# Attention and a routed feed-forward on one core: routing steps kept in their PSUM bank, the last batch routed as two units, the last output by quarters

### Which function is being tuned?

```python
h = layernorm(x)
q, k, v = h @ w_q, h @ w_k, h @ w_v            # 16 heads, 64 wide
x = x + h + softmax(q @ k.T / 8) @ v @ w_o
h = layernorm(x); xf = h.reshape(4096, 128)
probs = softmax(xf @ Wr)                       # 8 experts
eidx, p_tok = argmax(probs), max(probs)
rank = cumsum(onehot(eidx), axis=0) - onehot(eidx)   # order within the expert
keep = rank < 512
ye = relu(xe @ W1[e]) @ W2[e] * p_tok          # xe: the kept tokens of expert e
x = x + h + scatter(ye)
```

### What does the change do?

At the start, the low parts of the first keys are taken by GpSimd from copies that ScalarE makes, two projections of pair 1 move from ahead of pair 0 into its first oct, and the first transposition of maxima and the maxima of visit 4 move ahead of the projections of V. Sixteen matmuls without a use stand ahead of the first transposition, and forty after the last count of ranks.

In the routing, logits, comparisons and ranks stay in the PSUM bank in which the logits were made; counts of earlier units come from per-unit `totals` that TensorE multiplies with ones; the bank is given back only when the one-hot (or the slot) is done. The last batch is two units of four tiles.

At the end, TensorE takes the sums of four key tiles of the last half itself (two before) and its output is made in four quarters; the inverse roots move from GpSimd to VectorE; the last expert's four output tiles have banks and signals of their own. The residual of each batch but the last is stored inside the pairs.

```diff
-        LAST_BY_PE = 2
+        LAST_BY_PE = 4
+        ROUTED = [(b, 0, QT) for b in range(B - 1)] + [(B - 1, g * HT, HT) for g in range(2)]
+        def sums_bank(j, h):
+            return lent_qk if (j, h) == (LAST, 0) else ps_s[2]
+        last_banks = [lent_out, lent_max, ps_s[1], ps_s[0]]
+        def down_bank(e, st):
+            if e == E - 1:
+                return [lent_out, lent_max, ps_s[2], lent_turn][st][:, 0:P]
+            return [ps_z, lent_out][e % 2][:, st * P:(st + 1) * P]
...
# sync, in pair
+                if j > HP and j % HP == 1:
+                    store_residual(j // HP - 1)
...
# gpsimd
+            for g in range(2):
+                pool.wait_ge(first_copied, g + 1)
...
+                    pool.tensor_tensor(first_rest_k[r, c], first_keys[r, c], keysA[0][p][r, c].bitcast(F32),
+                                       ALU.subtract).then_inc(first_key_low, 1)
...
-            inverse_root(2 * B - 1)
-            number_rows(B - 1)
-            scatter(B - 1, range(QT))
+            for g in range(2):
+                scatter(B - 1 + g, range(g * HT, (g + 1) * HT))
...
# scalar, after the pairs
-            for g in range(2):
-                second_norm(B - 1, g)
-            for g in range(2):
-                copy_h2T(B - 1, g)
-            for g in range(2):
-                copy_sums(B - 1, g)
+            second_norm(B - 1, 0)
+            copy_h2T(B - 1, 0)
+            copy_sums(B - 1, 0)
+            split_high_w1(range(E // 2))
+            second_norm(B - 1, 1)
             shares(B - 1)
+            copy_h2T(B - 1, 1)
+            copy_sums(B - 1, 1)
+            shares(B)
+            split_high_w1(range(E // 2, E))
...
# vector
+            def choose(u, bank):
...
+                then(dve.tensor_reduce(top, made, AX_X, ALU.max))
+                dve.tensor_tensor(ex[:, t, :], made, wide(top, nt), ALU.subtract).then_inc(shifted, 1)
+                then(dve.tensor_tensor(same, made, wide(top, nt), ALU.is_equal))
+                then(dve.scalar_tensor_tensor(out=marked, in0=same, scalar=-float(E), in1=iota_e[:, 0:nt, :],
+                                              op0=ALU.mult, op1=ALU.add))
+                then(dve.tensor_reduce(first_e, marked, AX_X, ALU.min))
+                dve.tensor_tensor(hot_of(u).rearrange("p (t e) -> p t e", e=E), marked, wide(first_e, nt),
+                                  ALU.is_equal).then_inc(onehot_ready, 1)
...
+            def find_slots(u, bank):
...
+                then(dve.tensor_tensor(kept, made, hot_of(u).rearrange("p (t e) -> p t e", e=E), ALU.mult))
+                then(dve.tensor_reduce(rank, kept, AX_X, ALU.add))
                 dve.tensor_scalar(past, rank, float(CAP), float(E * CAP), ALU.is_ge, ALU.mult)
...
+                dve.scalar_tensor_tensor(out=scatter_at[:, t], in0=past, scalar=float(E * CAP), in1=slot,
+                                         op0=ALU.add, op1=ALU.add).then_inc(ranks_read, 1)
...
# vector, after the pairs
             scale_z(LAST, 0)
-            add_out(LAST, 0, B - 1, lent_out)
-            for quarter in range(4):
-                recip(LAST, 1, quarter)
-            scale_z(LAST, 1)
-            add_out(LAST, 1, B - 1, lent_qk)
-            for g in range(2):
-                second_moments(B - 1, g)
+            add_out(LAST, 0, B - 1, lent_max)
+            dve.wait_ge(wo_added, 2 * PAIRS - 1)
+            find_moments(2 * B - 1, B - 1, 0)
+            last_root(0)
+            scale_last(0)
+            scale_last(1)
+            add_last(0)
+            scale_last(2)
+            add_last(1)
+            scale_last(3)
+            add_last(2)
+            then(add_last(3))
...
+            last_root(1)
+            choose(B - 1, lent_turn)
+            add_totals(B - 1)
+            find_slots(B - 1, lent_turn)
+            find_shares(B - 1)
+            choose(B, lent_qk)
+            find_slots(B, lent_qk)
+            find_shares(B)
...
# tensor, in pair
                         if c is not None and oct == 2:
-                            pe.wait_ge(logits_copied, c + 1)
+                            pe.wait_ge(onehot_ready, c + 1)
...
+                    if last and oct == 3:
+                        project_out(LAST, 1, 0, lent_max)
                     values(j, par, oct)
...
# tensor, at the start
+            spin(16)
...
+            turn_max(0, 0, lent_max)
             project_qk(1, 1, 0, 0)
+            pe.wait_ge(first_cast, 8)
+            pe.wait_ge(c_copied, 1)
+            max_scores(4, 0, 1, 0)
             project_v(0, 0, 0, 0, ps_s[2])
             project_v(0, 0, 1, 0, ps_z)
-            turn_max(0, 0, lent_max)
-            project_qk(1, 1, 1, 0)
-            pe.wait_ge(first_cast, 8)
-            pe.wait_ge(qk_low, 2)
-            pe.wait_ge(c_copied, 1)
-            max_scores(4, 0, 1, 0)
             max_scores(5, 0, 1, 1)
...
# tensor, after the pairs
-            project_out(LAST, 1, 0, lent_out)
             softmax_sums(LAST, 1, LAST_BY_PE)
-            project_out(LAST, 1, 1, lent_qk)
-
-            pe.wait_ge(wo_added, 2 * PAIRS)
-            for g in range(2):
-                turn_h2(B - 1, g)
-            make_logits(B - 1)
-            count_ranks(B - 1)
+            turn_h2(B - 1, 0)
+            project_last(0)
+            make_logits(B - 1, lent_turn)
+            for quarter in range(1, 4):
+                project_last(quarter)
+            pe.wait_ge(last_added, 3)
+            turn_h2(B - 1, 1)
+            count_ranks(B - 1, lent_turn)
+            make_logits(B, lent_qk)
+            count_ranks(B, lent_qk)
+            spin(40)
```

More of the change, by code:

```diff
@@ L269, in routed, with part_of, hot_of, steps_of @@
             return b if odd == 0 and 0 <= b < B - 1 else None
+        ROUTED = [(b, 0, QT) for b in range(B - 1)] + [(B - 1, g * HT, HT) for g in range(2)]
+        def part_of(u):
+            b, t0, nt = ROUTED[u]
+            return slice(b * QT + t0, b * QT + t0 + nt)
+        def hot_of(u):
+            t = part_of(u)
+            return hot_b[:, t.start * E:t.stop * E]
+        def steps_of(u, bank):
+            nt = ROUTED[u][2]
+            return [bank[:, k * QT * E:(k * QT + nt) * E].rearrange("p (t e) -> p t e", e=E) for k in range(3)]
         def known(j, *which):
@@ L381, in _ @@
                              w_2.rearrange("e (c p) d -> c p e d", p=P)[c]).then_inc(w2_loaded, 16)
[L383 to L386, removed]
+            store_residual(B - 1)
             for b in range(B):
@@ L449, in number_rows, with scatter @@
                           channel_multiplier=1).then_inc(row_numbers, 1)
-            def scatter(b, tiles):
+            def scatter(u, tiles):
+                b, t0, nt = ROUTED[u]
                 pool.wait_ge(row_numbers, b + 1)
-                pool.wait_ge(index_ready, b + 1)
-                pool.wait_ge(sum_copied, 2 * b + 2)
+                pool.wait_ge(index_ready, u + 1)
+                pool.wait_ge(sum_copied, 2 * b + (t0 + nt) // HT)
                 for t in tiles:
@@ L498, in pair @@
                             number_rows(routed(j, "b"))
+                        if known(j, LAST) and (h, kt) == (0, 3):
+                            number_rows(B - 1)
                         if routed(j, "d") is not None and h == 1 and kt % 2 == 1:
@@ L638, in pair @@
                         copy_z(j, 0)
-                    if oct == 3:
+                    if oct == 3 and not last:
                         copy_sums_out(j, 0)
@@ L642, in pair @@
                         unit(j, oct, k)
-                    if oct < 2 and not last:
+                    if known(j, 0) and oct == 0:
+                        cast_qk(1, 1, 1)
+                    elif oct < 2 and not last:
                         cast_qk(j + 1, nxt, 2 + oct)
@@ L650, in pair @@
                         copy_v(j + 1, nxt, oct // 2, lent_out)
+                    if known(j, 0) and oct == 0:
+                        cast_qk(1, 1, 2)
                     if oct == 1:
@@ L681, in _ @@
             cast_first(3, first_q[0], queriesA, first_half)
+            for g in range(2):
+                act.activation(first_keys[:, g * HALF:(g + 1) * HALF], first_k[g], ACT.Copy).then_inc(first_copied, 1)
+            copy_max(0, 0, lent_max)
             cast_first(4, first_q[1], queriesA, second_half)
@@ L749, in first_moments, with inverse_root @@
                 find_moments(b, b, g)
[L751 to L754, removed]
+            def inverse_root(n, c):
+                v, y, t = (roots[:, n, k, c] for k in range(3))
+                dve.wait_ge(moments_ready, 2 * n + -(-c.stop // HT))
+                then(dve.tensor_scalar(v, moments[:, n, c, 1], EPS, None, ALU.add))
                 then(dve.tensor_scalar(y.bitcast(I32), v.bitcast(I32), -0.5, float(0x5F3759DF), ALU.mult, ALU.add))
@@ L768, in _ @@
                 first_moments(0, g)
[L769 removed]
+            inverse_root(0, slice(0, QT))
             for g in range(2):
@@ L774, in _, with wide @@
```

(89 more changed lines are left out.)

196 lines of the change are left out of this document (101 added, 95 removed).

### What did one profiled run look like?

One profiled execution on the slowest core, in us unless ns is written; L12 is line 12 of the kernel. 1 busy time (PEld: TensorE's weight loads), 2 busy tenths in 40 slices (PEclk: granted clock), 3 DMA queues, 4 the chain that ended last, 5 costly groups with the idle time before them and its releaser, 6 DMA issues.

```text
span 1588.8 us, 21747 instructions
## 1 busy us (share of the span) xinstructions
PE 1499.3 (94%) x7396; PEld 868.9 (55%) x7396; DVE 1079.7 (68%) x1319; ACT 817.1 (51%) x1597; POOL 1192.9 (75%) x679
## 2 busy tenths in 40 slices
PE   4999999999999999999999999999998989998295
PEld 2555555555555555555555555555565556554175
DVE  6577766677666777666776667777777786774232
ACT  2556555555555555555555555555654546453221
POOL 1798877787877878787777778788777978787324
PEclk8999999999999999999999999999999999999598
DMA  4333343433233333323322333333331333314230
GB/s 115 80 82 84 96 107 91 110 87 69 63 71 81 84 83 84 83 68 84 71 63 62 74 82 84 84 84 81 70 76 36 98 84 95 77 36 118 88 114 32
DMA packets 114510, 128.38 MB, mean 81 GB/s; under 512 B 40490, under 2 KB 65583, under 8 KB 114400
## 3 DMA queue, kind: packets, MB, share of 16 engines
q1 hardware_dynamic: 107488, 116.62, 30.9%
q0 software_dynamic: 2560, 6.14, 1.1%
q10 hardware_dynamic: 4352, 4.23, 0.8%
HBM read 18.91 MB, written 12.65 MB: 20 GB/s over the span
## 4 chain that ended last, share of the span: by engine, by line
PE 87%; DVE 5%; POOL 4%; issue 1%; DMA 1%; ACT 1%; another core or an unknown queue 0%; SPq 0%; POOLq 0%; DVEq 0%; ACTq 0%
PE ps_w L1089 26%; PE ps_w L1075 16%; PE ps_w L1076 14%; PE ps_m L1033 10%; PE ps_m L1107 3%; PE ps_m L1015 3%; PE ps_w L1099 3%; POOL acc L482 3%; PE ps_m L1006 2%; PE ps_m L1007 2%; PE ps_m L1008 2%; DVE mxw L842 2%; PE ps_w L1286 1%; POOL tokens_by_slot L457 1%; PE ps_m L1286 1%
## 5 line engine op out<-in xcount | busy, mean ns | idle before, releaser
L482 POOL TENSOR_TENSOR acc<-acc,ring 128x1024 f32<-128x1024 f32 x382 | 907.5, 2376 | 160.2 <-ACT ring L627 118.1
L842 DVE TENSOR_REDUCE mxw<-ps_m 128x1 f32<-128x1024 f32 x508 | 598.1, 1219 | 345.9 <-PE ps_m L1033 341.2
L627 ACT ACTIVATE ring<-ps_w 128x512 f32<-128x512 f32 x1024 | 544.7, 597 | 125.1 <-PE ps_w L1076 121.1
L1089 PE MATMUL ps_w<-ring,V 128*64 128x512 f32 x2048 | 467.7, 598 | 0.0
L1075 PE MATMUL ps_w<-queriesA,keysA 128*128 128x512 f32 x1024 | 433.7, 423 | 0.4 <-ACT ring L627 0.4
L1076 PE MATMUL ps_w<-queriesB,keysB 65*128 65x512 f32 x1024 | 408.4, 399 | 0.0
L1089 PEld LDWEIGHTS ps_w<-ring,V 128*64 128x64 f32 x2048 | 135.7, 136 | 265.6 <-issue 227.1
L482 POOL TENSOR_TENSOR acc<-ring 128x1024 f32<-128x1024 f32 x64 | 153.1, 2393 | 133.4 <-ACT ring L627 133.3
L1075 PEld LDWEIGHTS ps_w<-queriesA,keysA 128*128 128x128 f32 x1024 | 195.6, 191 | 89.4 <-issue 45.8
L851 DVE RECIPROCAL sums<-sums 128x128 f32<-128x128 f32 x252 | 229.0, 930 | 10.6 <-ACT sums L618 10.6
L1076 PEld LDWEIGHTS ps_w<-queriesB,keysB 65*128 65x128 f32 x1024 | 195.9, 191 | 34.7 <-issue 0.8
(11 more groups left out here) (140 smaller groups left out, 976.7 us busy)
## 6 DMA issues: line engine op xcount, KB each, us to landing
queriesA<-qk_high SPq DMA_DIRECT2D x248, 128.0 KB
keysB<-qk_high SPq DMA_DIRECT2D x124, 128.0 KB
keysA<-qk_rest SPq DMA_DIRECT2D x124, 128.0 KB, 2.4
queriesB<-qk_rest SPq DMA_DIRECT2D x124, 128.0 KB, 2.4
keysA<-qk_high SPq DMA_DIRECT2D x93, 128.0 KB
tokens_by_slot<-blank ACTq DMA_DIRECT2D x16, 258.0 KB, 4.0
ring<-tokens_by_slot SPq DMA_DIRECT2D x8, 516.0 KB, 7.3
wst<-in_L_attn_w_q SPq DMA_DIRECT2D x32, 64.0 KB, 2.1
```

The lines of the kernel that those rows point to most:

```text
L482: pool.tensor_tensor(acc[h][:, :], before, P_both(kt), ALU.add).then_inc(summed, 1)
L627: act.activation(P_tile(kt, p), ps_s[k % 3][:, :], ACT.Exp, scale=SCALE).then_inc(exp_done, 1)
L842: dve.tensor_reduce(mxw[h][:, p * HT + qt:p * HT + qt + 1], ps_v[banks][p], AX_X, ALU.max).then_inc(maxed, 1)
L1089: mm = pe.matmul(ps_z[p * DK:(p + 1) * DK, :], V[par][:, kt * P + p * DK:kt * P + (p + 1) * DK], P_tile(kt, p), start=(kt == 0), stop=(kt ...
```

### What were the times without the change?

| | |
|---|---|
| time, median of 3 runs | 1586.42 us (1584.79 to 1588.75) |
| profiled execution, its own time | 1590.52 us |
| profiled execution, span | 1588.8 us |
| mean granted TensorE clock | 0.971 |
| PE busy | 1499.3 us (94%) |
| VectorE (DVE) busy | 1079.7 us (68%) |
| ScalarE (ACT) busy | 817.1 us (51%) |
| GpSimd (POOL) busy | 1192.9 us (75%) |
| slices 1 and 37 to 40 of 40, granted clock in tenths | 8; 9, 5, 9, 8 |
| slices 1 and 37 to 40 of 40, PE busy in tenths | 4; 8, 2, 9, 5 |

### What was predicted before the run?

The prediction took the attention between the two ends as bound by TensorE. Start -4, middle +1, end -11 and last expert 0 sum to -14 us, from 1586.4 to about 1573 us, range 1566 to 1580.

### Faster or slower?

Run time went down by 1.7%.

The changed kernel takes 1560.09 us (median of 4 runs, 1559.04 to 1562.23); the kernel before, on the same chip, takes 1587.59 us (4 runs, 1584.79 to 1589.15). The ratio is 0.9829, 95% interval 0.9813 to 0.9846: 27.5 us less.

The account below looks back on a forecast made before the run.

Parts of the forecast that it names:

- The middle: Attention between the two ends: bound by TensorE with nearly the same work; TensorE's waits in six places charged 1 us.
- The charge for the longer holds: Routed pairs: TensorE waits for whole one-hot and slot chains in six places, mostly covered by three score tiles; 1 us lost.
- The start: Before visit 4's maxima: V projections and pair 1's second projection move behind them; first scores about 4 us earlier.
- The end: Last batch's chain, sums to landed scatter: quarters, VectorE's inverse roots and two units together save 11 us.
- the second unit's routing: Last batch: it hides behind the first unit's four scatters; the eight scatters keep their 11 us or so.
- The inverse roots: Last batch: on VectorE they are shorter than the 4.6 us between GpSimd's first step and 1479.5.
- The stall ahead of the last V products: Ending: TensorE waits for the first half's scaled output, perhaps at half clock; sums between 1 us earlier and 4 later.
- The last expert: Last expert's output: its wait isn't for TensorE, so own banks don't shorten it; 0 us.
- The 5.51 us: Wait of the last expert's output, laid by its place to the landing of an earlier scatter from the same buffer.
- the losing case: Holds and stores lose 3 us at each of six places, a halved clock takes the ending's gain: about 1592 us; slower 0.03.

### Why the prediction missed: the routed batches inside the pairs

**The middle is where it failed.** The prediction said that the attention between the two ends is bound by TensorE and that the change gives it nearly the same work there. It put what the change could win there at nothing, and charged 1 us of loss for TensorE's longer holds on the borrowed bank. Measured were 13.6 us of gain over the stretches in which batches 0 to 2 are routed. The main cause of the measured outcome: in the kernel before, VectorE's slot steps, a few elements each, had their inputs in SBUF alone and ran while GpSimd was adding up the probability tiles. Three of them took 2.07, 2.19 and 2.26 us instead of about 0.2 us, each ending with a GpSimd addition. They held up VectorE's next maximum, TensorE stood idle for 4.63 us and came back at half clock (score matmuls 0.43 us apart instead of 0.24). This cost 7 us at each of two batches; at the third GpSimd stood idle during the later steps, and they took 0.17 us. The change puts these operands into PSUM, where the same steps take 0.17 to 0.23 us, and moves them ahead of the maxima. With this part alone in the kernel before the time fell from 1587.2 to 1571.7 us, 15.5 us of the 27.5. With the operands put back into SBUF, order and count kept, the changed kernel rose from 1560.1 to 1569.5 us, and TensorE waited 6.3 us for the slots. So the operands' place is shown as a cause, worth at least 4.5 and 3.0 us of the 7 us at the two batches in the new order (the first product kept an input in PSUM there). What the order and one operation less add, no run takes apart.

By the Trainium skill, "SBUF — State Buffer", section "Who interferes with whom", a VectorE instruction with two SBUF inputs contends with a GpSimd instruction that reads SBUF, so does one in a mode with two ports (a scalar operation can be), whichever of the two starts first keeps the ports for its whole instruction while the other is blocked, and a reduction doesn't contend. The traces agree in what can be seen from outside: the product and the sum with two SBUF inputs took 2.07 and 2.26 us, the scalar operation 2.19 us, the reduction between them 0.22 us, and a product with one input in PSUM 0.21 us beside a running addition. In which mode the scalar operation ran no trace shows.

So the step that failed is the premise that TensorE is never short of work between the two ends. That it is nearly always busy there was taken as given. The summary in 40 slices showed 8 tenths instead of 9 in the two slices that hold the stalls (TensorE busy for 35.1 of 39.7 us in each), and the stretches from one copy of the maxima to the next are 21.7 or 22.1 us over most of the attention and about 29 us in two places. No row of the routed pairs was among those that the forecast went by.

**The charge for the longer holds was about right.** TensorE waits for the one-hot three times, 0.20 us each, and never for the slots: 0.6 us in all, against the 1 us charged. In some executions a fall of the clock comes on top. The granted clock of the changed kernel at the second batch, stretch by stretch (from:to, us, busy time of PE, PEld, DVE, ACT, POOL, then the clock):

```profile
1254.00:1256.00 2.00, 1.85 (x10) 1.24 (x9) 1.27 (x6) 1.06 (x3) 1.01 (x2) 1.00 0.00 0
1256.00:1258.00 2.00, 1.95 (x8) 0.72 (x10) 0.97 (x1) 0.56 (x2) 1.98 (x1) 0.58 0.03 8
1258.00:1260.00 2.00, 2.00 (x8) 0.58 (x6) 2.00 (x6) 0.00 (x0) 1.88 (x1) 0.57 0.00 0
```

The level falls from 2.4 GHz to near 1.2 GHz, sixteen value matmuls take 5.00 us instead of 3.65, and the stretch is 25.5 us long instead of 23.9. It is tempting to lay this to the wait for the one-hot, but the record speaks against the wait alone as the cause. The same wait of 0.20 us stands at the first batch of the same profile, and at all three batches in the profiles of the changed kernel with the moments moved back and with the slot operands in SBUF, and the value matmuls take 3.65 us there. In a profile of the old code (with own banks for the last expert), which has no such wait, the clock fell to 0.50 at the first batch all the same (the value matmuls took 5.04 us, the stretch 25.3 us):

```profile
1166.42 0.96 PE L1042 MATMUL ps_m<-keysA,queriesA 64*128 64x512 f32 x4
1167.31 5.04 PE L1098 MATMUL ps_w<-ring,V 128*64 128x512 f32 x16
```

Over all eight profiles the fall is in eight of fifteen such stretches with the wait and in one of nine without, so the wait may make it likelier. What decides it in one execution stays open. It is worth about 1.6 us each time.

**The start: right sign, wrong size on both sides.** Forecast was that the V projections and the second projection of pair 1, moved behind the maxima, bring the first scores 4 us earlier. They came 6.1 us earlier, 38.35 to 32.23 us. Of the 2 us above the forecast, 1.7 us go with the sixteen unused matmuls ahead of the first transposition, for which the forecast had no term: without them the first scores stand at 33.91 us, and the eight transpositions take 2.05 us instead of twice 0.66 us. But only 1.2 to 1.9 us of it were left when the routed pairs began, and the prediction, which had not weighed it, kept all 4. The next batch's moments had moved from the second oct to the third, GpSimd stood 7.5 us for them, fell behind and delivered the low halves of the tokens late, and TensorE waited. With the moments back where they were the kernel took 1555.1 us, 5.0 us less.

**The end was right.** Forecast were 11 us from the last sums to the landed scatter by routing the last batch in two units, by quarters of the last output and by inverse roots on VectorE. Measured are 10.3 us from the last copy of maxima to the last slot scatter; the first scatter comes 10.1 us earlier where 11.5 were forecast, and the eight take 10.0 us as before (10.2 us), so the second unit's routing does hide behind the first four. The inverse roots take 2.4 us on VectorE where GpSimd's took 4.6 us. The stall ahead of the last V products came as feared: products of V 4.30 us instead of 3.65 us, the sums done 13.3 us behind the last scores instead of 10.3 us, 3 us later, in the forecast's span of 1 earlier to 4 later. No run takes the parts of the ending singly.

**The last expert: right in what the change is worth, wrong in what the row meant.** The forecast was 0 for the banks, and two experiments measured it: with the shared bank back in the changed kernel it took 0.7 us more with overlapping intervals, and with own banks in the kernel before the ratio was 1.0003. The 5.51 us, laid to a scatter's landing, were in that one profiled execution only: with the shared bank the last output waited 2.45 us for TensorE, in the changed kernel and in the kernel before with the PSUM slot steps alone; with own banks it waited 0.7 us for the landing. In these profiles GpSimd's eight scatters, 1.28 us apart, set the end whatever the bank.

In sum, in us gained: start 1.2 instead of 4, middle 13.6 instead of -1, end 10.3 instead of 11, experts 0.9 instead of 0 (no run here isolates these 0.9). The errors partly cancel, which is luck: the overrated start and end hide 3.5 us of the 14.6 us that the forecast missed in the middle. Two of the forecast's sums don't come out of their own terms: 14 us off 1586.4 us are 1572.4 and not 1573 us, and the losing case, 18 us lost in the middle, 4 won at the start and nothing at the end, is about 1600 and not 1592 us. A term left at a guess because its engine was taken as saturated was larger than the two that were worked out.

### What carries over to other kernels?

Before calling a long loop bound by one engine, take a landmark that recurs in each round and look for the rounds that are longer than the rest; here two of some sixty held 14 us, and in the summary in slices they were no more than two digits of 8 among the 9s. Small VectorE steps with all their inputs in SBUF are not cheap next to a GpSimd that is busy most of the time (up to 2.26 us instead of 0.17 here): leave such operands in the PSUM bank where the matmul put them, but give the bank back before TensorE needs it. When a start is won, check who feeds the next round: a step moved by one oct gave back most of it here. And before a slow stretch is laid to a small wait beside it, look for the same wait in other profiles.

### What did the runs show of the hardware?

The first eight transpositions ran in 2.05 us, and in 1.32 us when sixteen unused matmuls had gone ahead, while the granted clock read 1.00 in both stretches: the start of a kernel can be slow without that column saying so. A VectorE instruction of 8 elements a partition took up to 2.26 us while GpSimd added 1024 elements a partition, and one of the same shape that started as an addition ended took 0.15 us. Behind a stretch of sixteen matmuls with 8 columns TensorE's granted clock fell to the lower level in some executions and was back at full within some 4 us: with an idle time of 0.20 us in eight of fifteen cases, and without one in one of nine. Two profiled executions with the same code for the experts differed by 0.4 us in each expert's period and by 3.8 us in one wait near the end (7.6 and 7.2 us; 6.21 and 2.45 us), so a wait that stands in one profile only should carry no term of a sum.
